# Query and key stacks copied inside SBUF one unit at a time, and a part of the gating moved from POOL to DVE

## The edit

It has five parts. (1) The stacks of the first attention are copied from the split parts in SBUF straight into the stacks, without DRAM, in 24 copies for each unit; one copy can repeat a part three times. Unit 0 and 1 are loaded first, then one unit after each of the shift rows 0, 1 and 3 to 6. (2) The buffer of the query stack is laid out by unit, so the two head pairs are no longer adjacent and the shift rows go in 12 copies for each half unit, before 6. (3) The first sequence's high part is written by ACT from PSUM, and the second sequence is split on POOL once units 0 to 3 are loaded; its values are projected after the leading maxima. (4) Layer 1's stacks are copied inside SBUF too, 24 copies for each sequence, before 12 from DRAM and 2 to it. (5) In the memory stage 28 of the first 112 gating steps and 8 of the last 16 go to DVE as one operation from PSUM, with the relu in it, and three of POOL's steps of every 8 wait until DVE reaches a run of maxima; both inner products of a step pair stand ahead of the gates on TensorE, and so do the relus on ACT; the subtraction ahead of the softmax of the picks (evd) stands one operation later.

```diff
-Q_PART = (0, 0, 1, 0, 2, 1)
-K_PART = (0, 1, 0, 2, 0, 1)
+STACKED = ((0, 3, slice(0, 1), slice(0, 3)), (3, 2, slice(1, 3), slice(0, 1)), (5, 1, slice(1, 2), slice(1, 2)))
+ROWS = sum(group[1] for group in STACKED)
 LEAD1 = 12
 LEAD0 = 12
 HALVES = 2 * UNITS
 HMAX = 32
 MAXES = HMAX * HALVES
-SHIFT0 = len(Q_PART) * D0
-SHIFT1 = len(Q_PART) * D1
+SHIFT0 = ROWS * D0
+SHIFT1 = ROWS * D1
...
-        QS = big[:, 0:16384].rearrange("p (s u x n) -> p u s x n", u=UNITS, s=2, x=2)
+        QS = big[:, 0:16384].rearrange("p (u x s n) -> p u s x n", u=UNITS, s=2, x=2)
+        QU = big[:, 0:16384].rearrange("p (u x n) -> p u x n", u=UNITS, x=2)
...
+        def by_pool(i):
+
+            return i % 8 not in (4, 5) if i < STEPS - STEPS_G else i % 2 == 0
+
+        def pool_steps(i):
+
+            return sum(by_pool(k) for k in range(i + 1))
+
+        def gated_by(eng, i):
+
+            if by_pool(i):
+                eng.wait_ge(gated_pool, pool_steps(i))
+            else:
+                eng.wait_ge(gated_dve, i + 1 - pool_steps(i))
+
+        def all_gated(eng, m):
+
+            eng.wait_ge(gated_pool, pool_steps(STEPS_G * m + STEPS_G - 1))
+            eng.wait_ge(gated_dve, STEPS_G * (m + 1) - pool_steps(STEPS_G * m + STEPS_G - 1))
...
-            def send_splits(b, scr, rows_, done, sent):
-
-                for w in range(2):
-                    sp.wait_ge(done, 6 * b + 3 * w + 3)
-                    sp.dma_start(scr[w][:, :, b * S:(b + 1) * S].rearrange("s c t -> c s t"),
-                                 splits[0:rows_, w]).then_inc(sent, 16)
-                sp.wait_ge(sent, 32 * (b + 1))
-
-            Q8 = big[:, 0:16384].rearrange("p (s b g n) -> p s b g n", s=2, b=B, g=8)
-            K8 = big[:, 32768:49152].rearrange("p (b g n) -> p b g n", b=B, g=8)
-            for b in range(B):
-                send_splits(b, (q_scr, k_scr), C, split_done, split_out)
-                sp.wait_ge(zeroed, 1)
-                for r in range(len(Q_PART)):
+            def stack(dst, w, c0, d, group, landed):
+
+                at, n, parts = group[0], group[1], group[2 + w]
+                src = splits[c0:c0 + d, w, parts, :]
+                if parts.stop - parts.start == 1:
+                    src = src.broadcast_to([d, n, S])
+                sp.dma_start(dst[at * d:at * d + n * d, :], src).then_inc(landed, 16)
+
+            def unit_stack(n, w, groups):
+
+                dst = (QU, KS)[w]
+                for x in range(2):
                     for par in range(2):
-                        at = 64 * par + D0 * r
-                        qsrc = q_scr[Q_PART[r], :, b * S:(b + 1) * S].rearrange("(g r d) t -> r d g t", r=2, d=D0)
-                        ksrc = k_scr[K_PART[r], :, b * S:(b + 1) * S].rearrange("(g r d) t -> r d g t", r=2, d=D0)
-                        for s in range(2):
-                            sp.dma_start(Q8[at:at + D0, s, b], qsrc[par][:, :, s * QC:(s + 1) * QC]).then_inc(stack_in[b], 16)
-                        sp.dma_start(K8[at:at + D0, b, :, :], ksrc[par]).then_inc(stack_in[b], 16)
+                        c0 = (4 * (n % 4) + 2 * x + par) * D0
+                        for i in groups:
+                            stack(dst[64 * par:64 * par + SHIFT0, n, x, :], w, c0, D0, STACKED[i], stack_in[n])
+
+            def load_unit(n):
+
+                if n == 0:
+                    sp.wait_ge(high_done, 2)
+                if n == 4:
+                    sp.wait_ge(split_late, 8)
+                unit_stack(n, 0, (0,))
+                if n == 0:
+                    sp.wait_ge(zeroed, 1)
+                    sp.wait_ge(high_done, 4)
+                unit_stack(n, 1, (1,))
+                if n == 0:
+                    sp.wait_ge(split_done, 2)
+                unit_stack(n, 0, (1, 2))
+                if n == 0:
+                    sp.wait_ge(split_done, 4)
+                unit_stack(n, 1, (0, 2))
+
             def send_shift(u):
 
                 n, qh = divmod(u, 2)
@@ -405,11 +439,18 @@
                 for i in range(3):
                     for par in range(2):
                         at = 64 * par + SHIFT0 + i
-                        sp.dma_start(QS[at:at + 1, n, qh, :, :].rearrange("o x (t n) -> o (x t) n", n=P),
-                                     sh[8 * par:8 * par + 8, i, :]).then_inc(shift_rows, 16)
-
+                        for x in range(2):
+                            sp.dma_start(QS[at:at + 1, n, qh, x, :].rearrange("o (t n) -> o t n", n=P),
+                                         sh[8 * par + 4 * x:8 * par + 4 * x + 4, i, :]).then_inc(shift_rows, 16)
+
+            load_unit(0)
+            load_unit(1)
             for u in range(HALVES):
                 send_shift(u)
+                if u < 2:
+                    load_unit(u + 2)
+                if 3 <= u < 7:
+                    load_unit(u + 1)
...
+            def stack1(b, w, groups):
+
+                for h_ in range(H1):
+                    for i in groups:
+                        stack((QS1, KS1)[w][:, b, h_, :], w, D1 * h_, D1, STACKED[i], stack1_in[b])
+
             for b in range(B):
-                send_splits(b, (q1_scr, k1_scr), E1, split1_done, split1_out)
-                for r in range(len(Q_PART)):
-                    at = D1 * r
-                    qsrc = q1_scr[Q_PART[r], :, b * S:(b + 1) * S].rearrange("(h d) t -> d h t", d=D1)
-                    ksrc = k1_scr[K_PART[r], :, b * S:(b + 1) * S].rearrange("(h d) t -> d h t", d=D1)
-                    sp.dma_start(QS1[at:at + D1, b, :, :], qsrc).then_inc(stack1_in[b], 16)
-                    sp.dma_start(KS1[at:at + D1, b, :, :], ksrc).then_inc(stack1_in[b], 16)
+                sp.wait_ge(split1_done, 6 * b + 1)
+                stack1(b, 0, (0,))
+                sp.wait_ge(split1_done, 6 * b + 3)
+                stack1(b, 0, (1, 2))
+                sp.wait_ge(split1_done, 6 * b + 4)
+                stack1(b, 1, (1,))
+                sp.wait_ge(split1_done, 6 * b + 6)
+                stack1(b, 1, (0, 2))
...
+            for n in range(4):
+                pool.wait_ge(stack_in[n], 16 * 24)
+            for w, src in enumerate((q_late, k_late)):
+                dst = splits[:, w]
+                pool.wait_ge(proj_out, 4 + 2 * w + 2)
+                pool.tensor_copy(dst[:, 0, :], src).then_inc(split_late, 1)
+                pool.wait_ge(split_late, 4 * w + 1)
+                pool.tensor_tensor(src, src, dst[:, 0, :], ALU.subtract).then_inc(split_late, 1)
+                pool.wait_ge(split_late, 4 * w + 2)
+                pool.tensor_copy(dst[:, 1, :], src).then_inc(split_late, 1)
+                pool.wait_ge(split_late, 4 * w + 3)
+                pool.tensor_tensor(dst[:, 2, :], src, dst[:, 1, :], ALU.subtract).then_inc(split_late, 1)
...
             for i in range(STEPS):
+                if not by_pool(i):
+                    continue
                 m, q = divmod(i, STEPS_G)
-                pool.wait_ge(inner_relu, i + 1)
+                pool.wait_ge(inner_relu, pool_steps(i))
                 if q == 0:
                     pool.wait_ge(ge_out, STEPS_G * (m + 1))
                 if i >= 2:
                     pool.wait_ge(acc_used, i - 1)
+                t, j = divmod(i + STEPS_G, 8)
+                if t < NT - 1 and j in (0, 6):
+                    pool.wait_ge(hot_made, 4 * t + j // 2 + 1)
+                if t < NT - 1 and j == 2:
+                    pool.wait_ge(pick_order, PICKS * (t + 1) + 3)
                 pool.tensor_tensor(gated[:, q % 2], relued[:, q % 2], ge[:, m % 2, 2 * q:2 * q + 2, :], ALU.mult)\
-                    .then_inc(gr_done, 1)
+                    .then_inc(gated_pool, 1)
...
+            for i, dst in enumerate((q_cm, k_cm)):
+                for j in range(2):
+                    at = slice(j * QC, (j + 1) * QC)
+                    act.wait_ge(proj, 2 * i + j + 1)
+                    act.activation(splits[:, i, 0, at], ps[:, 2 + 2 * i + j, :], ACT.Relu,
+                                   bias=cols[:, i:i + 1]).then_inc(high_done, 1)
+                    act.activation(dst[:, at], ps[:, 2 + 2 * i + j, :], ACT.Relu,
+                                   bias=cols[:, i:i + 1]).then_inc(proj_out, 1)
...
             def relu_inner(i):
 
+                if not by_pool(i):
+                    return
                 act.wait_ge(inner_ready, i + 1)
                 if i >= 2:
-                    act.wait_ge(gr_done, i - 1)
+                    gated_by(act, i - 2)
...
+            turn_ln(1)
+            pe.wait_ge(w_in, 16 * 8)
+            pe.wait_ge(fold_out, 8)
+            project(0)
+            project_v(0)
+            turn_ln(2)
+            project(1)
...
+                if i == 0 and qh == 0:
+                    pe.wait_ge(stack_in[n], 16 * 24)
...
-                pe.wait_ge(shift_rows, 16 * 6 * (u + 1))
+                pe.wait_ge(shift_rows, 16 * 12 * (u + 1))
...
-            pe.wait_ge(v_out, NT)
-            pe.wait_ge(stack_in[0], 16 * 36)
```

(147 more changed lines are left out.)

16 lines of the change are left out of this document (3 added, 13 removed).

## The computation

```python
# layer 0 attention (input normalised per token)
q = relu(x @ wq + bq); k = relu(x @ wk + bk); v = relu(x @ wv + bv)      # 16 heads of 8
attn = softmax(einsum('bqhd,bkhd->bhqk', q, k) / sqrt(8))
out = batch_norm(einsum('bhqk,bkhd->bqhd', attn, v) + x)
# layer 1 attention: 4 heads of 16, scores / 8 + pe; mean of a full and a windowed softmax; out @ Wout + bout
# layer 1 memory
s1t, i1 = top_k(s1, 8); s2t, i2 = top_k(s2, 8)
scores, best = top_k(s1t[:, None] + s2t[None, :], 8)
inner = einsum('bd,bhkd->bhk', x, w_down[indices])
vals  = relu(inner) * softmax(scores)
out   = einsum('bhk,bhkd->bd', vals, w_up[indices])
```

## Baseline

| what | value |
|---|---|
| time, median of 3 (lowest to highest) | 1299.06 us (1298.12 to 1302.07) |
| profiled execution: own time, span | 1298.0 us, 1296.3 us |
| busy PE, DVE, ACT, POOL | 1032.7, 1077.0, 565.5, 299.9 us |
| from 60 to 150 us: busy DVE, busy PE | 27.55 of 90, 25.83 of 90 |
| from 200 to 300 us: busy DVE, busy PE, granted clock | 97.88, 94.53 of 100, 1.00 |
| from 1050 to 1150 us: busy DVE, busy PE, busy POOL, granted clock | 99.38, 91.19, 45.99 of 100, 0.95 |
| from 1240 to 1296 us: busy DVE, busy PE | 8.14, 52.46 of 56 |

### Its profile

How to read it: one execution, slowest core, us unless ns; L and a number is a source line. 1 busy time by engine, 2 the same in 40 slices (tenths; PEclk the granted TensorE clock), 3 DMA queues, 4 the chain that set the end, 5 groups by cost and what they waited for, 6 DMA issues and landing times. The chain is left out here.

```text
span 1296.3 us, 27601 instructions
## 1 busy us (share of the span) xinstructions
PE 1032.7 (80%) x11110; PEld 500.6 (39%) x11110; DVE 1077.0 (83%) x2982; ACT 565.5 (44%) x786; POOL 299.9 (23%) x203
## 2 busy tenths in 40 slices
PE   6607099999999997569888877557999988999898
PEld 3401021212121213321223313235776666776677
DVE  6508099999999992879899887899999999999940
ACT  5300077777777776210244664123333333333333
POOL 7000000000000002000154161003444444444446
PEclk7655599999999999765599888557899999999999
DMA  2565500000000003063000000000000000000000
GB/s 67 89 80 72 51 2 1 2 1 2 2 1 2 2 2 131 9 93 45 2 1 2 3 1 2 1 2 3 2 7 3 6 7 3 6 3 6 5 4 9
DMA packets 17727, 23.64 MB, mean 18 GB/s; under 512 B 5993, under 2 KB 11581, under 8 KB 17344
## 3 DMA queue, kind: packets, MB, share of 16 engines
q1 hardware_dynamic: 16992, 20.83, 9.5%
q0 software_dynamic: 608, 1.06, 0.3%
HBM read 15.81 MB, written 5.77 MB: 17 GB/s over the span
## 5 line engine op out<-in xcount | busy, mean ns | idle before, releaser
L1222 DVE TENSOR_REDUCE mhalf<-ps 128x1 f32<-128x512 f32 x512 | 316.6, 680 | 78.2 <-PE ps L783 78.0
L592 ACT ACTIVATE probs<-ps 128x1024 f32<-128x1024 f32 x256 | 249.8, 1022 | 178.0 <-PE ps L803 178.0
L522 POOL TENSOR_TENSOR probs<-dist,big 128x512 f32<-128x512 f32 x128 | 192.6, 1506 | 316.2 <-PE ps L1075 210.0
L783 PE MATMUL ps<-big 48*128 48x512 bf16 x512 | 180.8, 407 | 93.2 <-DMA big<-k_scr 41.2
L783 PEld LDWEIGHTS ps<-big 48*128 48x128 bf16 x512 | 40.4, 94 | 304.2 <-DVE mhalf L1222 194.1
L1064 PE MATMUL ps<-xT,big 128*128 128x256 f32 x512 | 153.6, 427 | 0.0
L803 PE MATMUL ps<-big 51*128 51x512 bf16 x512 | 140.8, 386 | 3.4 <-ACT probs L592 2.0
L673 ACT ACTIVATE big<-ps 128x512 f32<-128x512 f32 x128 | 69.5, 594 | 162.0 <-PE ps L1054 160.1
L1075 PE MATMUL ps<-probs,big 128*128 128x256 f32 x512 | 139.6, 398 | 0.6 <-POOL probs L522 0.6
L1054 PE MATMUL ps<-splits,vall 64*128 64x32 bf16 x6144 | 88.8, 176 | 63.6 <-DVE splits L1607 63.4
L813 PE MATMUL ps<-probs,big 128*32 128x512 f32 x1024 | 137.1, 608 | 0.7 <-ACT probs L592 0.5
(11 more groups left out here) (204 smaller groups left out, 1314.2 us busy)
## 6 DMA issues: line engine op xcount, KB each, us to landing
big<-k_scr SPq DMA_DIRECT2D x36, 128.0 KB, 7.1
big<-q_scr SPq DMA_DIRECT2D x48, 64.0 KB
big<-L_ffn_w_down_in SPq DMA_DIRECT2D x1, 2048.0 KB, 8.1
big<-L_ffn_w_up_in SPq DMA_DIRECT2D x1, 2048.0 KB, 12.6
q_scr<-splits SPq DMA_DIRECT2D x2, 768.0 KB, 6.3
k_scr<-splits SPq DMA_DIRECT2D x2, 768.0 KB, 14.7
big<-sh SPq DMA_DIRECT2D x96, 2.0 KB
big<-q_scr SPq DMA_DIRECT2D x12, 128.0 KB, 6.4
```

Source lines behind the costliest of these rows:

```text
L522: pool.tensor_tensor(gated[:, q % 2], relued[:, q % 2], ge[:, m % 2, 2 * q:2 * q + 2, :], ALU.mult)\
L592: act.activation(probs[:, V % 2, 2 * pr:2 * pr + 2, :], score_ps[:, E % 2], ACT.Exp, scale=D0 ** -0.5).then_inc(exp_done, 1)
L783: pe.matmul(ring_slot(ring_no["max", k]), QS[HEADS_AT[par], n, qh, x, qt * P:(qt + 1) * P], KS[HEADS_AT[par], n, x, kh * QC:(kh + 1) * QC] ...
L1222: dve.tensor_reduce(mhalf0[:, u % 2, 8 * par + 4 * x + qt, kh:kh + 1], ring_wait(ring_no["max", k]), X, ALU.max)\
```

## Expected

Transfers were taken to bound the time ahead of the first attention stage, DVE the attention and memory stages. 1299 - 73 + 55 - 14 = 1267 us, taken as 1263 for slightly faster copies; range 1220 to 1290.

## Measured

New time over old: 0.9506, so faster.

The changed kernel takes 1234.58 us (median of 4 runs, 1233.47 to 1239.63) against 1299.1 us beside it: ratio 0.9506, 95% interval 0.9489 to 0.9522. That is 64.5 us less; 36 us were forecast.

A forecast was written before the change was run, and what follows sets the result against it.

The forecast's parts named there:

- The start: Ahead of the first attention stage: unit 0's stacks need only its own 24 copies, first half unit near 88, 73 us saved.
- Layer 1's stacks: Layer 1's stacks, copied inside SBUF after the change, were counted as nothing in the sum.
- The row copies: Half-unit boundaries of attention: 12 shift-row copies instead of 6 put about 4 us on each of 15, roughly 55 us lost.
- a falling clock: Strongest way to be slower: TensorE's clock falls in new gaps, with delayed shift rows and DVE stalls; 1310 us, slower 0.06.
- the 4 us taken off the total: Whole kernel: copies may issue a little faster when each moves half as much, so 1263 was taken instead of 1267.
- The memory stage: Memory loop: 56 us of DVE lengthening mostly goes, 28 gates on DVE give back 34 us; 14 us counted as saved.
- a nearly full TensorE: Memory stage: TensorE is nearly full there, so only 14 us were counted as saved.
- the last 16 steps: End of the memory stage, behind its loop: the final 16 steps were counted as nothing.
- The price of a gate on DVE: Memory loop: about 1.2 us per gate, as two reductions of 0.62 us; 28 gates give back 34 us.
- The lengthening: Memory loop: 0.5 us of DVE per POOL gate for 112 gates, 56 us, of which most goes.

## Review

### Why the direction was right and two terms were too small

**The main cause.** The kernel became 64.5 us faster because of the memory stage. There POOL's multiplications with the gates, 112 in the loop, made DVE stand still for 0.6 us each on average, and DVE paces that loop (363 us busy of 373). By sums over the operations' forms DVE's operations were 65 us longer than the same operations are where they were least disturbed; after the change 5 us. Against that DVE does 28 gates more in the loop, 19 us. With the edit of the memory stage alone the kernel took 1243.2 us instead of 1297.85, 54.7 us less. The other parts nearly cancel: the stage ahead of the first attention became 73 us shorter, and the attention stage 64 us longer.

**The start: right.** The forecast was that the first half unit starts near 88 us instead of 161, since unit 0 waits for its own 24 copies only, and that the moved projection of the values ends last ahead of it. That projection released TensorE at 88.15 us, and the first exponential came at 89.3 us instead of 162.5.

**Layer 1's stacks: right.** They were counted as nothing. The whole stretch they lie in kept its length: from the start of the last exponential of the first attention to the memory stage's first one-hot matrix it is 335.4 us, before 335.7.

**The row copies: right in kind, too small by 9 us.** The forecast was that 12 copies instead of 6 put about 4 us on each of 15 boundaries, 55 us (15 times 4.0 would have been 60). The stage grew by 63.6 us, and with that one edit on the kernel before the time rose by 64 us (ratio 1.0501). The mean wait for the rows rose from 0.9 to 3.7 us, about 40 us in all, so the wait itself was put too high. What the sum left out is the clock: TensorE's granted clock in the stage fell from 0.99 to 0.91, its 2079 matmuls took 345.0 us instead of 321.0, and DVE waited for them again a few us behind each gap, which is where the rest of the 63.6 us lies. The two errors partly cancelled. The forecast named a falling clock only among the ways to be slower and gave it no price in the sum. The copies' price by itself was well read: 0.62 us each after, 0.67 before; that halved copies issue a little faster was right too, but the 4 us taken off the total for it did not come, as the stage was 9 us dearer.

**The memory stage: the step that was mis-sized.** The sum was 56 us of lengthening, most of it gone, less 34 us for 28 gates on DVE, less something for a nearly full TensorE: 14 us. Measured: 47.1 us in the loop and 6.6 us behind it, where the last 16 steps were counted as nothing. Three terms of the loop were off.
- The price of a gate on DVE. I took it for two reductions of 512 elements, 1.2 us. A step has 512 elements in all, as the profile's own row for POOL said (128x512), and the gate took 0.69 us: 19 us for 28, not 34. This was the largest error, 15 us.
- The lengthening. 0.5 us for each gate was near (65 us over 107 gates of the loop's window, 0.6 each), but all of it went except some 5 us.
- TensorE. I read 91% busy in the loop as a limit that would take back a part. Its granted clock there was 0.92, and 0.99 after: it had waited 44.6 us for DVE's one-hot weights, after the change 4.6 us, and the same matmuls became shorter. No run separates the clock from the shorter waits.

The loop's busy times (columns as in any table of stretches: length, PE, PEld, DVE, ACT, POOL, granted clock), of the kernel before and after:

```profile
878.00:1251.00 373.00, 328.76 (x6346) 257.01 (x6347) 362.94 (x1364) 134.17 (x262) 165.62 (x107) 0.92 0.02 5
```

```profile
868.00:1194.00 326.00, 315.31 (x6463) 245.93 (x6464) 318.31 (x1392) 119.48 (x237) 105.39 (x82) 0.99 0.02 5
```

More matmuls in 13 us less of TensorE's time. It is nearly full now (315.3 of 326 us), so a further gain on DVE would probably be worth little here; no run shows it. The lengthening that went less the gates' price makes 41 of the loop's 47.1 us; DVE's idle time fell by 2.4 us more, and the few us left are not assigned.

Behind the loop TensorE had fewer matmuls left, 252 instead of 369 in the last 39 and 45 us. The 6.6 us belong to the memory stage's edit: the end took 39.1 us instead of 45.7 with that edit alone, and 42.4 us with the new order alone, so about half comes with the order. What the 8 gates on DVE give of the rest no run isolates.

The total, 28 us below the forecast of 1263, lay inside its range of 1220 to 1290 with room, but the memory stage was off by 40 us of its 54. Had the gain there been the 14 us of the sum, the kernel would still have been faster, by an estimate some 25 us: the direction did not hang on that term, the size did.

**What made the lengthening go away.** It took several edits together. Each was taken back or made alone in a run:
- The new order alone (both inner products and relus of a pair ahead of the gates) on the kernel before: 10 us faster. The gates came in pairs, but beside other operations: 58 us of lengthening stayed.
- The changed kernel with the old order: 1272.03 us, 37 us slower than with the new one. A tie holds the first gate of a pair back until a run of maxima starts; in the old order the second gate comes later and hits the next sum.
- The changed kernel without ties: 1246.43 us, 12 us slower. Untied gates that meet DVE's one-hot operations mostly wait for them (2.0 us each instead of 1.29) and then work beside the maxima, so only 8 us of lengthening came back.
- The changed kernel with all gates of the loop on POOL: 1240.51 us, 6 us slower. DVE saves 19 us of gates and gets 27 us of lengthening.

So ties and order belong together, and the gates on DVE are nearly an even trade. With the order in place, ties added 12 us to the gates on DVE, and gates on DVE 6 us to the ties. Without the order the two together leave about 15 us (25 us, of which some 10 are the other parts of the change); neither was run alone without it, and the moved subtraction was not run by itself.

How a collision looks in the trace of the kernel before, POOL's row and then DVE's (start, length):

```profile
1003.70 1.26 POOL L522 TENSOR_TENSOR probs<-dist,big 128x512 f32<-128x512 f32 x1 [1.75 <-PE ps L1075]
```

```profile
1003.84 1.16 DVE L1519 TENSOR_SCALAR probs<-probs 128x64 uint16<-128x64 uint16 x1
1004.92 0.17 DVE L1520 TENSOR_SCALAR probs<-probs 128x64 uint16<-128x64 uint16 x1
```

POOL holds until 1004.96 and DVE's small operation ends at 1005.00. It worked 0.17 us, as its twin shows, and waited for the rest. And how two gates run beside maxima in the kernel after:

```profile
1010.90 2.53 POOL L589 TENSOR_TENSOR probs<-dist,big 128x512 f32<-128x512 f32 x2 [9.95 <-DVE splits L1705]
```

```profile
1010.65 1.14 DVE L1581 MAX8 probs<-ps 128x8 f32<-128x64 f32 x8
1013.44 0.40 DVE L1699 TENSOR_TENSOR tmp<-iota_v,probs 128x512 bf16<-128x512 bf16 x1
```

Both gates are over at 1013.43, and the operation behind the maxima starts at 1013.44 with its full speed; neither engine lost time.

The Trainium skill, "SBUF — State Buffer", section "SBUF: two separate sides", states that DVE and GpSimd share a pair of ports as an exclusive lock for a whole instruction, and that a DVE operation needs it in a two-port mode, or with two inputs in SBUF against a GpSimd operation that reads SBUF. The pairs of rows above agree: 1.26 us of POOL make 0.17 us of DVE into 1.16, and beside MAX8 POOL's two gates take 2.53 us, 1.27 each. In which mode DVE's small operation ran, the traces do not show.

### What to carry to other kernels

Look for one operation on the pacing engine whose mean is several times that of a twin of the same form, and for the other engine's instruction that overlaps it. Here placing that instruction beside operations that do not collide was worth far more than moving a quarter of it to the other engine (6 us), once the order upstream let it arrive there in one piece. Count small copies on the path from a result to its user by the queue's time for each (0.6 us here), not by bytes: a layout that splits a 2 KB row in two cost 64 us over 15 boundaries. No run has the new start with the six row copies; from the 64 us, such a kernel would be some 60 us faster still, which is an estimate. And when TensorE looks nearly full, read its granted clock first: at 0.92 it had room that came back at 0.99.

### What the runs showed of the hardware

- A copy of 1 KB between parts of SBUF holds SP's queue nearly as long as one of 2 KB: 0.62 us (12 in 7.40 us) and 0.67 us (6 in 4.03 us).
- Waits of TensorE's weight loads of 3.7 us (2.8 us between the matmuls) at every boundary, 25.8 us apart, took TensorE's granted clock from 0.99 to 0.91 as the mean of the stage; the kernel with the 12 row copies alone shows the same 0.91.
- POOL waits for DVE as well as DVE for POOL: without ties its gates took 2.0 us each on average in the loop (157.97 us for 79), with them 1.29 (105.39 for 82). That costs nothing where POOL does not pace the loop.
